# GpSimd in place of VectorE for x - x_hi of the five head pieces of x, in a graph layer on eight cores

**Profiler page.** The page is one execution under the profiler, slowest core; times in us unless marked ns, Lnnn a source line. Parts: engine busy times, 40 slices in busy tenths (PEclk is TensorE's granted clock), DMA queues, the critical chain, the costliest instruction groups (busy, mean ns, idle before and its releaser), DMA issues.

```text
span 161.7 us, 1968 instructions; the slowest of 8 cores (160.3 to 161.7 us)
## 1 busy us (share of the span) xinstructions
PE 155.1 (96%) x723; PEld 127.4 (79%) x723; DVE 133.6 (83%) x146; ACT 133.3 (82%) x125; POOL 0.8 (0%) x8
## 2 busy tenths in 40 slices
PE   7889999999999999999999999999999999999990
PEld 2568888887788888888888888888888888889990
DVE  1599999885999999999999998798877975987273
ACT  4386569977999999999999999989889399994700
POOL 1000000000000000000000000000000000000000
PEclk9999999999999999999999999999999999999999
DMA  5999999999899999999899768676786294010001
GB/s 149 196 323 328 316 339 334 284 321 307 203 284 314 345 269 311 348 316 319 329 320 332 258 253 276 245 290 237 259 259 235 61 290 197 11 54 0 2 31 44
DMA packets 9659, 38.75 MB, mean 240 GB/s; under 512 B 1072, under 2 KB 2096, under 8 KB 6192
## 3 DMA queue, kind: packets, MB, share of 16 engines
q1 hardware_dynamic: 9360, 38.28, 73.1%
q10 hardware_dynamic: 288, 0.33, 0.7%
HBM read 38.08 MB, written 0.52 MB: 239 GB/s over the span
## 4 chain that ended last, share of the span: by engine, by line
PE 73%; DMA 14%; SPq 7%; DVE 2%; ACT 1%; issue 1%; DVEq 0%
PE mask_ps L591 14%; PE edge_ps L607 14%; PE edge_ps L603 14%; PE edge_ps L602 14%; PE mask_ps L592 14%; DMA raw<-adj 14%; SPq L299 5%; SPq L279 2%; ACT raw L366 1%; PE node_out_ps L613 1%; PE edge_out_ps L613 1%; DVE mask L435 1%; SPq L284 0%; DVE normed L492 0%; DVE stats L554 0%
## 5 line engine op out<-in xcount | busy, mean ns | idle before, releaser
L442 DVE TENSOR_TENSOR adj_lo<-raw,adj_hi 128x2048 fp32r<-128x2048 f32 (+2 forms) x43 | 74.9, 1741 | 8.7 <-ACT adj_hi L375 8.7
L375 ACT ACTIVATE adj_hi<-raw 128x2048 fp32r<-128x2048 f32 (+2 forms) x43 | 63.2, 1476 | 11.9 <-DMA raw<-adj 10.0
L366 ACT ACTIVATE raw<-raw 128x2048 f32<-128x2048 f32 (+1 forms) x28 | 60.3, 2154 | 2.4 <-DVE adj_lo L442 2.4
L591 PE MATMUL mask_ps<-mask,x_hi 128*128 128x512 f32 x128 | 50.6, 396 | 1.4 <-DVE mask L435 1.3
L602 PE MATMUL edge_ps<-adj_hi,x_hi 128*128 128x512 f32 (+1 forms) x140 | 51.3, 372 | 0.0
L603 PE MATMUL edge_ps<-adj_hi,x_lo 128*128 128x512 f32 (+1 forms) x140 | 51.1, 371 | 0.0
L592 PE MATMUL mask_ps<-mask,x_lo 128*128 128x512 f32 x128 | 49.8, 389 | 0.0
L435 DVE TENSOR_SCALAR mask<-raw 128x2048 fp32r<-128x2048 f32 (+2 forms) x43 | 40.8, 948 | 8.4 <-PE mask_ps L592 4.8
L607 PE MATMUL edge_ps<-adj_lo,x_hi 128*128 128x512 f32 (+1 forms) x140 | 36.7, 371 | 0.0
L591 PEld LDWEIGHTS mask_ps<-mask,x_hi 128*128 128x128 f32 x128 | 24.2, 189 | 8.1 <-issue 3.3
L603 PEld LDWEIGHTS edge_ps<-adj_hi,x_lo 128*128 128x128 f32 x140 | 26.4, 188 | 4.6
(11 more groups left out here) (37 smaller groups left out, 28.7 us busy)
## 6 DMA issues: line engine op xcount, KB each, us to landing
raw<-adj SPq DMA_DIRECT2D x27, 1024.0 KB, 7.0
x_stage<-x SPq DMA_DIRECT2D x14, 256.0 KB, 7.8
raw<-adj SPq DMA_DIRECT2D x11, 256.0 KB, 7.0
raw<-adj SPq DMA_DIRECT2D x4, 512.0 KB, 10.3
x_own<-x SPq DMA_DIRECT2D x3, 128.0 KB, 7.0
params_sb<-params SPq DMA_DIRECT2D x1, 320.0 KB, 8.7
raw<-adj ACTq DMA_DIRECT2D x1, 256.0 KB, 3.3
out<-normed SPq DMA_DIRECT2D x1, 256.0 KB, 2.0
```

The lines of the kernel that those rows point to most:

```text
L366: act.activation(slots, slots, ACT.Relu, scale=NEG_SCALE, accum_out=neg_sums[:, n:n + 1]).then_inc(negatives_added, 1)
L375: act.activation(adj_hi[:, g % SPLIT_RING, span], raw[:, g % RAW_RING, span], ACT.Copy).then_inc(hi_ready, 1)
L442: dve.tensor_tensor(adj_lo[:, g % SPLIT_RING, span], raw[:, g % RAW_RING, span], adj_hi[:, g % SPLIT_RING, span].bitcast(F32), ALU.subtrac ...
L591: pe.matmul(into[:], x_tile(x_hi, k), mask_unit[:, cols(t, t + 1)], start=k == 0, stop=False)
```

**Old kernel.**

- time, median of 3: 163.58 us (163.44 to 163.78)
- the profiled execution's own time: 163.46 us
- its span, slowest core: 161.7 us (cores 160.3 to 161.7)
- busy: TensorE: 155.1 us (96%)
- busy: VectorE: 133.6 us (83%)
- busy: ScalarE: 133.3 us (82%)
- busy: GpSimd: 0.8 us, 8 instructions
- VectorE, x_lo of the head pieces (L427, from x_own): 5 instructions, 1.8 us
- VectorE, x_lo of the other pieces (L427, from x_stage): 14 instructions, 9.6 us
- chain that ended last: TensorE 73%, DMA 14%, SyncE's queue 7%, VectorE 2%

**Task.**

```python
pos = (adj > 0).astype(x.dtype)
neg = (adj < 0).astype(x.dtype)
node = jnp.concatenate([pos @ x, neg @ x], axis=1) @ node_weight + node_bias
edge = (adj @ x) @ edge_weight + edge_bias
out = layernorm(x + relu(node) + edge)
```

**Modification.** GpSimd, after its first two memsets, waits for each of the five x_hi head pieces and writes the x_lo piece. VectorE skips these five, and waits once for all five before its own first x_lo piece, so that the counter x_lo_ready stays in order.

```diff
@@ gpsimd
             pool.memset(ones[:], 1.0).then_inc(constants_set, 1)
+            for n in range(X_HEAD):
+                pool.wait_ge(x_hi_ready, n + 1)
+                span = slice(*x_pieces[n])
+                pool.tensor_tensor(x_lo[:, span], x_raw(n), x_hi[:, span].bitcast(F32), ALU.subtract).then_inc(x_lo_ready, 1)
             pool.memset(identity[:], 0.0).then_inc(identity_cleared, 1)
@@ vector, split_x
                 dve.wait_ge(x_hi_ready, n + 1)
+                if n == X_HEAD:
+
+                    dve.wait_ge(x_lo_ready, X_HEAD)
                 span = slice(*x_pieces[n])
@@ vector, main loop
                 for i in range(len(pieces(g))):
-                    if g in X_BY_PIECE:
-                        for n in x_due(g, i):
-                            split_x(n)
                     mask_positive(g, i)
                     split_adj(g, i)
-                    if g not in X_BY_PIECE:
-                        for n in x_due(g, i):
+                    for n in x_due(g, i):
+                        if n >= X_HEAD:
                             split_x(n)
```

**Effect.** The kernel now needs 0.77% more time.

The changed kernel takes 164.94 us (median of 6, 164.37 to 165.21) against 163.56 us before (median of 6): ratio 1.0077, 95% interval 1.0058 to 1.0097. It is slower by 1.4 us, outside the predicted range of 163.1 to 164.4 us. The profiled execution took 164.37 us, the shortest of the six, its slowest core 162.4 us. A ratio is taken over all executions and not from the two medians, so it differs a little from their quotient.

What follows compares the result with a forecast made beforehand. The prediction took the first 19 us as paced by the first adj pieces' arrival, and TensorE as the chain from 38.83 us on. Minus 0.1 us in the head, given back at 38.8 us, made zero: 163.5 us (163.1 to 164.4).

Steps and rivals of the forecast that it cites:

- The step that GpSimd has time for five subtractions, and that only the third lies near the path: In the head, GpSimd has time for five subtractions taking VectorE 1.8 us; only the third delays TensorE, barely 0.1 us.
- The price: In the head, one GpSimd subtraction of 128x256 with two inputs was estimated at 0.6 to 1.0 us.
- The step that TensorE can gain 0.1 us, because VectorE is relieved of 0.34 us before the mask of the third piece's unit: At 11.22 us, TensorE's first product of that unit could start at most about 0.1 us earlier.
- The step that the end stays put, since TensorE has 0.3 us of slack at 38 us in a wait for an adj unit: At 38.83 us TensorE starts unchanged, whether it came 0.1 us earlier or up to 0.3 us later.
- The strongest other way that the prediction named: Third head subtraction about 2 us, TensorE's unit starting at 12.2 us, about 164.3 us; slower by over 0.2% had chance 0.24.

**Why the prediction was wrong.**

The prediction was no change, 163.5 us (163.1 to 164.4); measured were 164.94 us against 163.56 us.

**Main cause.** GpSimd's subtractions of the five head pieces of x and VectorE's masks and subtractions do not run at the same time, and while VectorE goes from one instruction to the next GpSimd can be passed over again and again. On the slowest core of the changed kernel GpSimd's fourth subtraction took 3.4 us instead of the 0.8 to 1.3 us of six other cores, until VectorE ran out of work at 16.24 us, and TensorE, which had nothing else to do, started 1.14 us late. With VectorE made to wait for each of GpSimd's pieces, so that GpSimd gets its turn, the kernel took 164.03 us, 1.0028 of before instead of 1.0077: about 0.8 of the 1.3 us, by these ratios, go with GpSimd's missing turn. The remaining 0.28% stays with VectorE's instructions that wait for GpSimd in their turn (a mask of 0.42 us takes 0.97 us) and with the added waits; its split was not measured. What decides whether GpSimd is passed over stays open: on another core of the changed kernel the same subtraction, issued during a mask too, ran right behind that mask and took 0.93 us.

**The step that GpSimd has time for five subtractions, and that only the third lies near the path.** This step failed. In the kernel before, on the slowest core, the fourth piece had 2 us, from x_hi at 13.8 us to TensorE's start on it at 15.9 us, which is ample for the 0.6 to 1.0 us that the prediction gave a subtraction (start and length in us first):

```profile
13.39 0.42 ACT L360 ACTIVATE x_hi<-x_own 128x256 fp32r<-128x256 f32 x1
...
15.86 0.39 PE L591 MATMUL mask_ps<-mask,x_hi 128*128 128x512 f32 x1
```

The price was right: 0.74 us on a core where VectorE stood idle, 0.7 to 1.0 us for most of these subtractions. The time until GpSimd's turn comes was left out. With only the fourth piece on GpSimd the ratio was 1.0053, with only the first three 1.0014 (0.9994 to 1.0033).

**The step that TensorE can gain 0.1 us, because VectorE is relieved of 0.34 us before the mask of the third piece's unit.** Failed: GpSimd's third subtraction stretched that mask by 0.55 us on the slowest core, more than the relief, and on the median of the cores TensorE started there at 11.0 us, as before.

**The step that the end stays put, since TensorE has 0.3 us of slack at 38 us in a wait for an adj unit.** Failed by being read from one core. That wait was on the chain of one core of the profile before; on the other seven TensorE ran on from the head, and so it did on every core after. From the last piece of the third unit every core needs 141.8 to 142.4 us to the end, before and after, so a late start in the head is a late end, and the time is that of whichever of eight cores was hit worst.

**The strongest other way that the prediction named: GpSimd is slow beside a busy VectorE, a third subtraction of about 2 us, and 164.3 us.** The right mechanism, put on the third piece and held too small: the fourth took 3.4 us, and with the fourth back on VectorE and the others on GpSimd the fifth took 4.3 us and the kernel 165.24 us. How long a subtraction takes that is passed over is set not by GpSimd's own work but by when VectorE next pauses.

The Trainium skill, "SBUF — State Buffer", section "Who interferes with whom", says that a VectorE instruction with two SBUF inputs or in a two-port mode and a GpSimd instruction that reads SBUF exclude each other, and that the first issued blocks the other until it is done. The trace agrees on the exclusion in both directions (0.42 to 0.97 us for VectorE's mask, 3.4 us for GpSimd's subtraction). It differs on the order: issued during a mask that ended at 13.76 us, GpSimd's subtraction got its turn only after five VectorE instructions that were issued later, at 16.24 us.

The Trainium skill, "GPSIMD Engine Reference", section "Elementwise — side-by-side cycle accounting", gives 4497 ns for an add of 2048 columns on GpSimd; for 256 columns that makes an estimate of 0.56 us by this page, scaled with the columns. The trace agrees: with only the fourth piece on GpSimd, 0.58 us passed on the slowest core from VectorE's last end to GpSimd's (16.14 to 16.72 us). From issue to end the shortest in the changed kernel took 0.74 us.

**What to carry to other kernels.**

Moving work from VectorE to GpSimd beside a VectorE that never pauses does not run the two in parallel: price it, at worst, with the time to VectorE's next pause, and ask who waits for the result. If it must be moved, give GpSimd its turn with a wait on VectorE, which here brought the loss from 0.77 to 0.28%. None of the divisions tried here, first three, last two, fourth alone or all but the fourth piece on GpSimd, was faster than the kernel before. On eight cores read the slack on every core, since the worst one sets the time.

**What the runs showed of the hardware.**

GpSimd's wait can last until VectorE's next pause. With the five subtractions done on both engines, VectorE's own kept and GpSimd's read by no one, two GpSimd subtractions of 128x256, which take 0.74 us each where VectorE stands idle, took 14.24 us together on one core, beside some twenty VectorE instructions that all ran at their usual length. It need not: other subtractions of the same shape got their turn behind a single VectorE instruction with no pause and took 0.8 to 1.0 us, and what decides is not shown. Once GpSimd is at work, VectorE is the one that waits: 0.42 to 0.97 us for a mask of 128x512, 0.68 to 1.23 us for a subtraction of 128x512, both 0.55 us more.
